# Routed experts: weight splits in three instructions a block instead of seven, one chunk on GpSimd instead of two, rows split first

### What does this kernel compute?

```
E, F, TOP_K = 8, 352, 2
topk_w, topk_idx = top_k(softmax(x @ gate_weight.T), TOP_K)
combine = zeros(T, E).at[arange(T)[:, None], topk_idx].add(topk_w)
gu = einsum('th,efh->tef', x, gate_up_weights)
act = silu(gu[..., :F]) * gu[..., F:]
y = einsum('tef,te,ehf->th', act, combine, down_weights)
y = y + shared(x)
```

### What was edited?

ScalarE rounds gate-up in two halves (chunks 0 and 1, chunks 2 and 3) and down in one instruction; VectorE subtracts chunks 0 and 1 together, chunk 2 alone, and down in one; GpSimd subtracts chunk 3 alone. In the step, ScalarE's copies of hidden and rows and VectorE's low parts of them stand ahead of all weights of n+2. A half is rounded when its second chunk has been used, and down when all of the down product before it is done.

```diff
@@ -1270,11 +1270,17 @@
                     return 0
                 return self.eng.value_load(block_expert[0:1, bass.ds(m, 1)], min_val=self.least, max_val=E - 1)
 
-        def gu_raw(e, c):
-            return raw[0][:, bass.ds(e, 1), c].rearrange("p e n -> p (e n)")
-
-        def d_raw(e, j):
-            return raw[1][:, bass.ds(e, 1), j].rearrange("p e n -> p (e n)")
+        def gu_raw(e, c0, c1):
+            return raw[0][:, bass.ds(e, 1), c0:c1].rearrange("p e c n -> p (e c n)")
+
+        def d_raw(e):
+            return raw[1][:, bass.ds(e, 1)].rearrange("p e j n -> p (e j n)")
+
+        def gu_part(w, c0, c1):
+            return w[:, c0:c1].rearrange("p c n -> p (c n)")
+
+        def d_all(w):
+            return w[:].rearrange("p j n -> p (j n)")
 
         @block.sync
         def _(sp):
@@ -1343,8 +1349,12 @@
                     pe.wait_ge(s_gate, n + 1)
                     pe.wait_ge(s_h, n + 1)
                 for c in pieces:
-                    if streamed:
-                        pe.wait_ge(s_gulo[c % 2], 2 * n + c // 2 + 1)
+                    if streamed and c == 0:
+                        pe.wait_ge(s_gulo[0], 2 * n + 1)
+                    if streamed and c == 2:
+                        pe.wait_ge(s_gulo[0], 2 * n + 2)
+                    if streamed and c == 3:
+                        pe.wait_ge(s_gulo[1], n + 1)
                     for k in range(2):
                         f = slice(k * F, (k + 1) * F)
                         mm = matmul3(pe, gu_ps[:, u, k, 0:F], xT[:, u, c, :], xT_lo[:, u, c, :], gu_hi[:, c, f],
@@ -1367,8 +1377,8 @@
                 pe.wait_ge(s_hTl, n + 2)
                 pe.wait_ge(s_y, n + 1)
                 for j in range(FC):
-                    if streamed:
-                        pe.wait_ge(s_dlo, FC * n + j + 1)
+                    if streamed and j == 0:
+                        pe.wait_ge(s_dlo, n + 1)
                     mm = matmul3(pe, y_ps[:, u, :], hT[:, j, :], hT_lo[:, j, :], d_hi[:, j, :], d_lo[:, j, :],
                                  j == 0, j == FC - 1)
                     if streamed:
@@ -1423,18 +1433,18 @@
                 act.wait_ge(s_h, n + 1)
                 act.activation(act_gate[:, u], gu_ps[:, u, 0, 0:F], ACT.Silu).then_inc(s_gate, 1)
 
-            def gu_high(m, c, e):
+            def gu_high(m, half, e):
 
                 if not isinstance(m, int) or m >= 1:
-                    act.wait_ge(s_gu_used, KC * (m - 1) + c + 1)
-                act.activation(gu_hi[:, c], gu_raw(e, c), ACT.Copy).then_inc(s_guhi, 1)
+                    act.wait_ge(s_gu_used, KC * (m - 1) + 2 * half + 2)
+                act.activation(gu_part(gu_hi, 2 * half, 2 * half + 2), gu_raw(e, 2 * half, 2 * half + 2),
+                               ACT.Copy).then_inc(s_guhi, 1)
 
             def d_high(m, e):
 
-                for j in range(FC):
-                    if not isinstance(m, int) or m >= 1:
-                        act.wait_ge(s_d_used, FC * (m - 1) + j + 1)
-                    act.activation(d_hi[:, j], d_raw(e, j), ACT.Copy).then_inc(s_dhi, 1)
+                if not isinstance(m, int) or m >= 1:
+                    act.wait_ge(s_d_used, FC * m)
+                act.activation(d_all(d_hi), d_raw(e), ACT.Copy).then_inc(s_dhi, 1)
 
             def hidden_copy(n):
                 act.wait_ge(s_ht, n + 3)
@@ -1448,15 +1458,13 @@
                     if left >= 2:
                         if left == 2:
                             act.wait_ge(next_loaded, 64)
-                        e = expert(n + 2)
-                        gu_high(n + 2, 0, e)
-                        gu_high(n + 2, 1, e)
                     hidden_copy(n)
                     if left >= 3:
                         rows_copy(n + 2, u)
                     if left >= 2:
-                        gu_high(n + 2, 2, e)
-                        gu_high(n + 2, 3, e)
+                        e = expert(n + 2)
+                        gu_high(n + 2, 0, e)
+                        gu_high(n + 2, 1, e)
                         silu(n + 1, 1 - u)
                     d_high(n + 1, expert(n + 1))
                 else:
@@ -1472,11 +1480,11 @@
             if streamed:
                 act.wait_ge(loaded, 48 * E)
                 e0, e1 = expert(0), expert(1)
-                for c in range(KC):
-                    gu_high(0, c, e0)
+                for half in range(2):
+                    gu_high(0, half, e0)
                 rows_copy(1, 1)
-                for c in range(KC):
-                    gu_high(1, c, e1)
+                for half in range(2):
+                    gu_high(1, half, e1)
                 silu(0, 0)
                 d_high(0, e0)
             else:
@@ -1497,18 +1505,17 @@
                 dve.wait_ge(s_ht, n + 1)
                 dve.tensor_tensor(hidden[:, u], act_gate[:, u], gu_ps[:, u, 1, 0:F], ALU.mult).then_inc(s_h, 1)
 
-            def gu_low(m, c, e):
-
-                dve.wait_ge(s_guhi, KC * m + c + 1)
-                dve.tensor_tensor(gu_lo[:, c], gu_raw(e, c), gu_hi[:, c].bitcast(F32), ALU.subtract).then_inc(
-                    s_gulo[0], 1)
+            def gu_low(m, half, e):
+
+                c0, c1 = (0, 2) if half == 0 else (2, 3)
+                dve.wait_ge(s_guhi, 2 * m + half + 1)
+                dve.tensor_tensor(gu_part(gu_lo, c0, c1), gu_raw(e, c0, c1), gu_part(gu_hi, c0, c1).bitcast(F32),
+                                  ALU.subtract).then_inc(s_gulo[0], 1)
 
             def d_low(m, e):
 
-                for j in range(FC):
-                    dve.wait_ge(s_dhi, FC * m + j + 1)
-                    dve.tensor_tensor(d_lo[:, j], d_raw(e, j), d_hi[:, j].bitcast(F32), ALU.subtract).then_inc(
-                        s_dlo, 1)
+                dve.wait_ge(s_dhi, m + 1)
+                dve.tensor_tensor(d_all(d_lo), d_raw(e), d_all(d_hi).bitcast(F32), ALU.subtract).then_inc(s_dlo, 1)
 
             def gathered(m, par, i):
 
@@ -1535,15 +1542,14 @@
                     dve.tensor_tensor(y[:, u], res[:, u], y_ps[:, u], ALU.add).then_inc(s_y, 1)
 
             def step(n, u, i, left):
-                if streamed and left >= 2:
-                    e = expert(n + 2)
-                    gu_low(n + 2, 0, e)
                 dve.wait_ge(s_hT, n + 2)
                 dve.tensor_tensor(hT_lo[:], ht_ps[:], hT[:].bitcast(F32), ALU.subtract).then_inc(s_hTl, 1)
                 if left >= 3:
                     rows_low(n + 2, u)
                 if streamed and left >= 2:
-                    gu_low(n + 2, 2, e)
+                    e = expert(n + 2)
+                    gu_low(n + 2, 0, e)
+                    gu_low(n + 2, 1, e)
                 if left >= 2:
                     product(n + 1, 1 - u)
                 if streamed:
@@ -1560,10 +1566,10 @@
             if streamed:
                 e0, e1 = expert(0), expert(1)
                 gu_low(0, 0, e0)
-                gu_low(0, 2, e0)
+                gu_low(0, 1, e0)
                 rows_low(1, 1)
                 gu_low(1, 0, e1)
-                gu_low(1, 2, e1)
+                gu_low(1, 1, e1)
                 product(0, 0)
                 d_low(0, e0)
             else:
@@ -1596,10 +1602,9 @@
             def gu_low(m):
 
                 e = expert(m)
-                for c in range(1, KC, 2):
-                    pool.wait_ge(s_guhi, KC * m + c + 1)
-                    pool.tensor_tensor(gu_lo[:, c], gu_raw(e, c), gu_hi[:, c].bitcast(F32), ALU.subtract).then_inc(
-                        s_gulo[1], 1)
+                pool.wait_ge(s_guhi, 2 * m + 2)
+                pool.tensor_tensor(gu_part(gu_lo, 3, 4), gu_raw(e, 3, 4), gu_part(gu_hi, 3, 4).bitcast(F32),
+                                   ALU.subtract).then_inc(s_gulo[1], 1)
 
             def step(n, u, i, left):
                 if left >= 2:
```

### What does the profiler show before the change?

One profiled execution on the slowest core, in us unless ns is written; L12 is line 12 of the kernel. 1 busy time (PEld: TensorE's weight loads), 2 busy tenths in 40 slices (PEclk: granted clock), 3 DMA queues, 4 the chain that ended last, 5 costly groups with the idle time before them and its releaser, 6 DMA issues. The chain is left out here.

```text
span 2093.3 us, 32467 instructions
## 1 busy us (share of the span) xinstructions
PE 1836.7 (88%) x9426; PEld 1567.4 (75%) x9426; DVE 1294.0 (62%) x1896; ACT 848.8 (41%) x1304; POOL 730.3 (35%) x488
## 2 busy tenths in 40 slices
PE   7679999499799998895968999999959889999798
PEld 5457777388688887894646888888748788888798
DVE  2267676533699999453646554555343389999755
ACT  1133322122588887221224232323112178888521
POOL 0033332322355554220006353434242145555322
PEclk9989999699899999997999999999969999999999
DMA  8843451289322321467772313130049812232255
GB/s 287 261 154 144 175 182 64 87 296 321 130 71 70 132 70 65 144 198 277 209 226 81 111 36 111 36 114 25 21 160 315 316 54 70 89 119 74 71 178 174
DMA packets 175678, 299.22 MB, mean 143 GB/s; under 512 B 15234, under 2 KB 67074, under 8 KB 173314
## 3 DMA queue, kind: packets, MB, share of 16 engines
q1 hardware_dynamic: 131458, 248.13, 35.1%
q0 software_dynamic: 10368, 33.56, 5.0%
q10 hardware_dynamic: 33792, 16.78, 2.8%
HBM read 183.86 MB, written 114.56 MB: 143 GB/s over the span
## 5 line engine op out<-in xcount | busy, mean ns | idle before, releaser
L1601 POOL TENSOR_TENSOR m_gu_lo<-m0w_gu,m_gu_hi 128x704 fp32r<-128x704 f32 x80 | 155.1, 1939 | 156.0 <-ACT m_gu_hi L1430 155.9
L1601 POOL TENSOR_TENSOR m_gu_lo<-m1w_gu,m_gu_hi 128x704 fp32r<-128x704 f32 x80 | 154.0, 1925 | 157.5 <-ACT m_gu_hi L1430 157.5
L1430 ACT ACTIVATE m_gu_hi<-m1w_gu 128x704 fp32r (+1 forms) x160 | 126.3, 793 | 31.4 <-PE m1e_gu_ps L99 27.3
L1430 ACT ACTIVATE m_gu_hi<-m0w_gu 128x704 fp32r (+1 forms) x160 | 126.2, 793 | 30.6 <-PE m0e_gu_ps L99 26.1
L1583 POOL DMA_INDIRECT sorted_rows<-m_src,m_slot x64 | 61.9, 968 | 156.6 <-DMA m_src<-xn 133.3
L97 PE MATMUL t_s_ps<-t_a_hi,t_x_hi 128*128 128x512 f32 x256 | 107.5, 420 | 7.5 <-DVE t_z L846 5.4
L1503 DVE TENSOR_TENSOR m_gu_lo<-m0w_gu,m_gu_hi 128x704 fp32r<-128x704 f32 x80 | 106.8, 1335 | 6.9 <-ACT m_gu_hi L1430 6.8
L1503 DVE TENSOR_TENSOR m_gu_lo<-m1w_gu,m_gu_hi 128x704 fp32r<-128x704 f32 x80 | 106.0, 1326 | 7.9 <-ACT m_gu_hi L1430 7.9
L97 PE MATMUL t_q_ps<-t_wq_hi,t_x_hi 128*128 128x512 f32 x256 | 102.7, 401 | 5.8 <-ACT t_qsq L713 4.1
L97 PE MATMUL t_o_ps<-t_v_hi,t_p_hi 128*128 128x512 f32 x256 | 105.3, 411 | 2.3 <-DVE logits L877 1.9
L97 PE MATMUL m1e_gu_ps<-m_gu_hi,m1e_xT 128*128 128x352 f32 x312 | 105.1, 337 | 0.6 <-DVE m_gu_lo L1503 0.6
(11 more groups left out here) (350 smaller groups left out, 5325.0 us busy)
## 6 DMA issues: line engine op xcount, KB each, us to landing
expert_rows<-m_y SPq DMA_DIRECT2D x78, 256.0 KB, 2.0
v<-p_v_st SPq DMA_DIRECT2D x64, 256.0 KB, 4.1
a<-p_a_st ACTq DMA_DIRECT2D x64, 256.0 KB, 5.6
a_raw<-a SPq DMA_DIRECT2D x32, 512.0 KB, 6.4
v_raw<-v SPq DMA_DIRECT2D x32, 512.0 KB, 8.9
m_src<-xn SPq DMA_DIRECT2D x64, 256.0 KB, 4.6
m_res<-x SPq DMA_DIRECT2D x64, 256.0 KB, 6.2
m0w_gu<-in_gu SPq DMA_DIRECT2D x9, 1408.0 KB, 7.9
```

The lines of the kernel that those rows point to most:

```text
L1430: act.activation(gu_hi[:, c], gu_raw(e, c), ACT.Copy).then_inc(s_guhi, 1)
L1601: pool.tensor_tensor(gu_lo[:, c], gu_raw(e, c), gu_hi[:, c].bitcast(F32), ALU.subtract).then_inc(s_gulo[1], 1)
```

### How fast was the old version?

| | |
|---|---|
| time, median of 3 runs | 2094.68 us (2091.42 to 2096.96) |
| span of the profiled execution | 2093.3 us |
| expert stage of layer 1, first to last gate-up matmul | 1679.3 to 1962.1 us |
| VectorE in it: chunk of gate-up, piece of down (mean) | 1326, 832 ns |
| VectorE: low hidden, low rows, product, result (mean) | 545, 676, 513, 678 ns |
| ScalarE: chunk of gate-up, piece of down (mean) | 793, 628 ns |
| ScalarE: hidden, rows, silu (mean) | 474, 591, 447 ns |
| VectorE, three pieces of down back to back, shortest seen | 1.88 us |

### What was predicted before the run?

It took VectorE, disturbed by GpSimd, to bound the expert stage: 6.1 + 0.8 + 0.1 = 7.0 us a block, gaining 0.3 us for each of 78 blocks, about 25, less some 3 at the ends: 2073 us, range 2050 to 2102.

### What happened to the run time?

Slower: a run takes 2.3% more time than it did.

The changed kernel took 2141.73 us (median of 4 runs, 2138.55 to 2146.4) against 2093.05 us for the kernel before (median of 4, 2088.99 to 2096.96): ratio 1.023, 95% interval 1.0199 to 1.0262, so 2.3% slower. The profiled execution spans 2143.6 us against 2093.3, which is 50.3 us more. The expert stage, from the first to the last gate-up matmul, grew from 282.8 to 302.7 us in layer 1 (1705.7 to 2008.4 here) and from 283.3 to 300.9 us in layer 0, together 37.5 us. The way from the shared stage into the expert stage and out of it to the next shared stage grew by 1.2 to 3.9 us each time, 9.3 us over both layers; the remaining 3.5 us lie elsewhere.

A forecast was written before the change was run, and what follows sets the result against it.

The forecast's parts named there:

- the 1.5 of the kernel before: Expert stage: GpSimd's disturbance of VectorE per block so far, two chunks at 0.45 us and three down pieces at 0.2.
- what held the kernel before: Expert stage: TensorE needs 6.71 us a block, takes 7.32; the missing 0.61 is waiting for hidden's low part, late from VectorE.
- VectorE's undisturbed work of about 6.1 us: Expert stage, per block: VectorE's seven instructions come to about 6.6 us, less about 0.5 for overlapping neighbours.
- with half of GpSimd's work I take 0.8: Expert stage: GpSimd's disturbance of VectorE falls from 1.5 to 0.8 us a block once GpSimd keeps one chunk.
- the forecast block of 7.0: Expert stage: VectorE's 6.1 us undisturbed, 0.8 of disturbance and 0.1 for waits, in place of 7.32 us a block.
- 0.1 us for waits: Expert stage: allowance of 0.1 us a block for waits, added to VectorE's work and disturbance.
- the wait for the first half: Expert stage: a smaller wait, for the first half of gate-up weights, may replace the one for hidden's low part.
- 3 us for the ends of both stages: Ends of both expert stages: the coarser pieces cost some 3 us there.
- The strongest way to the other side: Expert stage: GpSimd's subtraction hits VectorE every block at 1.4 us; block 7.6, kernel 2117 us; chance of any slower result 0.18.

### Why was the prediction wrong?

The prediction was 2073 us with a range of 2050 to 2102; the changed kernel took 2141.7 us, 2.3% slower.

**The main cause.** VectorE and GpSimd do not subtract weights at the same time: whichever comes second stands still until the first is done. In the changed kernel GpSimd starts its one chunk in nearly every block just before VectorE wants to do its chunk 2, which then takes 2.32 us on average instead of 0.88. VectorE's list had become so full that little absorbs this: in the typical block of 7.8 us VectorE is idle for at most 0.3. Its own work had grown by about 0.6 us a block with the chunk that it took over (durations that add up to 6.65 us, against 0.88 + 0.88 + 1.88 + 2.41 = 6.05 in the kernel before), and the 1.44 us lost to GpSimd are about the 1.5 of the kernel before. With GpSimd's chunk left out the kernel took 2086.4 us, and with that chunk given to VectorE too, 2087.6 us: 54 to 55 us less, more than the whole loss of 49. The 2.32 us agree with the Trainium skill, SBUF — State Buffer, section "SBUF: two separate sides", which calls the port pair that the two engines share "an exclusive lock, not a bandwidth split" and says that whichever starts first has it for the whole instruction.

**Right: what held the kernel before.** The prediction had TensorE's own pace of 6.71 us a block, and a wait for the low part of hidden because VectorE is late. The change took that wait from 20.5 to 0.8 us a stage.

**Right: VectorE's undisturbed work of about 6.1 us.** In the changed kernel its durations, with chunk 2 counted at the 0.88 us that it takes without GpSimd, come to 1.62 + 0.88 + 0.51 + 1.75 + 0.68 + 0.54 + 0.67 = 6.65 us, less the 0.5 by which neighbours overlap.

**Wrong, and decisive: "with half of GpSimd's work I take 0.8".** The prediction took the 1.5 us a block by which GpSimd disturbed VectorE before, and scaled it by the amount of GpSimd's work. But it did not shrink with that work: GpSimd's one remaining chunk cost 2.32 - 0.88 = 1.44 us, about as much as its two did before. Of the 0.8 us by which the forecast block of 7.0 was too short, this term makes 0.64. What is lost depends on which instruction of VectorE stands in line when GpSimd has begun, and in the runs it could be shifted but not removed. With GpSimd held back until chunk 2 was done, it met the down weights (2.34 us instead of 1.75; 2123.6 us). With seven single splits instead of three joined ones it met chunk 2 and the down pieces by turns (2116.6 us).

**Wrong: 0.1 us for waits.** In the changed kernel itself this term was off by little: 7.8 us less 6.15 of work and 1.44 of disturbance leaves 0.2. It shows once the disturbance is gone. Even without GpSimd the joined kernel came only to 2086 us, equal to the kernel before, where the sum without any disturbance would have been TensorE's own pace. Joined pieces are handed over late, and TensorE waits for them: 20.9 us a stage ahead of its weight loads, for the low part of the first half of gate-up. With that half split in two chunks again, still without GpSimd, gate-up waited only 0.6 us in all for low weights and the kernel took 2080.8 us at 6.98 us a block, with VectorE idle 0.72 us of it. What then keeps it above 6.71 was not settled. The prediction did name the wait for the first half, but gave it no price of its own. The Trainium skill, Perfetto Trace Analysis, section "Optimizing Scalar/DVE Operations", has both sides: grouping into larger operations for an engine that is saturated, breaking up where an engine only causes gaps on others. This case agrees with the second: 0.6 us after the half was broken up, against 20.9 before it.

**Too small: 3 us for the ends of both stages.** The ways into and out of the expert stages took 9.3 us more.

**The strongest way to the other side was the one that came.** The prediction's main rival had GpSimd's one subtraction collide with VectorE in every block at the full 1.4 us, 7.6 us a block and 2117 us. The block took 7.8; of the 0.2 more the trace shows 0.16 to 0.3 in every second block, and a few longer gaps, as VectorE waiting for ScalarE to round the first half. The stages grew by 37.5 us, where 7.6 us a block makes 22, and their ends by 9.3, for which that sum had nothing; these two make the 25 us by which it fell short.

**The order was not at fault, at least with joined splits.** With the old order put back into the joined kernel, the first half of the weights ahead of hidden and rows, it took 2190.8 us, 49 us more: the low part of hidden then stands behind the joined first half, and TensorE waited 63.1 us a stage for it. The order by itself was not tried with single splits.

### What carries over to other kernels?

Where two engines exclude each other, count what the second one loses as the rest of the first one's instruction: ask which instruction stands in line at the moment the other starts, and don't scale the old loss by the amount of work. If the engine that is waited for can do the other's share itself in less time than it loses standing in line (here 0.74 us against 1.44), let it. Joining instructions saves some time (here 1.62 us for two chunks in place of 2 x 0.88 on VectorE) but hands over later; where a buffer is rewritten each turn, add up the ring from its last use to its next use with the joined durations before joining.

### What did the runs show of the hardware?

The timeline of the kernel before shows how complete the exclusion is: it has it in both directions, and also the exception.

```profile
1758.97 1.70 POOL L1601 TENSOR_TENSOR m_gu_lo<-m1w_gu,m_gu_hi 128x704 fp32r<-128x704 f32 x1 [0.97 <-ACT m_gu_hi L1430]
...
1759.74 1.69 DVE L1503 TENSOR_TENSOR m_gu_lo<-m1w_gu,m_gu_hi 128x704 fp32r<-128x704 f32 x1
...
1764.70 1.94 POOL L1601 TENSOR_TENSOR m_gu_lo<-m1w_gu,m_gu_hi 128x704 fp32r<-128x704 f32 x1 [4.02 <-ACT m_gu_hi L1430]
...
1764.98 0.54 DVE L1542 TENSOR_TENSOR m1e_hT_lo<-m1e_ht_ps,m1e_hT 128x384 fp32r<-128x384 f32 x1
...
1765.45 0.67 DVE L1493 TENSOR_TENSOR m1e_xT_lo<-m1e_xt_ps,m1e_xT 128x512 fp32r<-128x512 f32 x1
...
1771.38 0.87 DVE L1503 TENSOR_TENSOR m_gu_lo<-m1w_gu,m_gu_hi 128x704 fp32r<-128x704 f32 x1
...
1771.40 2.46 POOL L1601 TENSOR_TENSOR m_gu_lo<-m1w_gu,m_gu_hi 128x704 fp32r<-128x704 f32 x1 [2.29 <-ACT m_gu_hi L1430]
```

At 1759 GpSimd was 0.77 us ahead and took 1.70 us, as it does when nothing stands in its way, while VectorE's chunk took 1.69 instead of 0.88. At 1771.4 VectorE was 0.02 us ahead and took its usual 0.87 us, while GpSimd's chunk took 2.46. At 1764.7 GpSimd was running, and VectorE's subtractions for hidden and rows, which read one operand from PSUM, took their usual 0.54 and 0.67 us. So in this trace the exclusion holds between instructions that take both operands from SBUF, and the ones with an operand in PSUM pass. The Trainium skill, SBUF — State Buffer, section "SBUF: two separate sides", names VectorE instructions "with two SBUF inputs" among those that take the lock, and this trace agrees: 1.69 us instead of 0.88 with two SBUF inputs, 0.54 and 0.67 unchanged with one.
